# Graph-layer kernel: GpSimd's long operations moved in the first batches and issued in pieces of 256 columns

### What is the reference?

```python
def reference(x, adj, W, a, bias_a, bias_W, W1, bias, prelu_a):   # x 8x1024x128, adj 8x1024x1024
    h = relu(layernorm(x))
    XW = h @ W
    s_j, s_i = XW @ a[0, :128], XW @ a[0, 128:]
    den = exp(s_i[:, :, None] + s_j[:, None, :] + bias_a)
    num = adj @ den
    att = where(num != 0, den / where(num != 0, num, 1), 0)
    x = x + adj @ (att @ XW) + bias_W
    h = relu(layernorm(x))
    g = adj @ (h @ W1.T) + bias
    return x + where(g >= 0, g, prelu_a * g)
```

### Which lines change?

On GpSimd, every bias addition and every lower part is issued as two operations of 256 columns instead of one of 512. In the first batches GpSimd's bias addition of batch 1 waits for VectorE's column exponents of batch 1 instead of for g of batch 0, its second half stands behind the first root of batch 0, the second lower part of batch 0 waits for g of batch 1, the set-up of the bias stands behind it, and the bias additions of batch 3 stand between the lower parts of batch 1. ScalarE's set-up of the bias stands one centring later, and the turned sum of batches 1 and 3 is kept after a centring instead of before it. TensorE takes the first three chunks of batch 0's row sums before the column sums and the fourth right behind them; for batch 1 the fourth chunk stands before the turned sum, and the weighted sums stand ahead of one quarter of batch 0's product.

```diff
--- before.py
+++ after.py
@@ -44,6 +44,9 @@
 
     def half(h):
         return slice(HT * h, HT * (h + 1))
+
+    def quarters(h):
+        return (slice(HT * h, HT * h + HT // 2), slice(HT * h + HT // 2, HT * (h + 1)))
 
     shrink = H_SCALE ** -2.0
     halved = (0, B - 1)
@@ -280,13 +283,17 @@
             def add_bias(b, h):
                 pool.wait_ge(x_in[b % X_RING], 16 * (b // X_RING) + 16)
                 since(pool, x1_ready, 2 * (b - RING) + h + 1)
-                tt(xb_sb[b % RING][:, half(h), :], x_sb[b % X_RING][:, half(h), :],
-                   bw_sb.unsqueeze(1).broadcast_to((P, HT, F)), ALU.add).then_inc(xb_ready, 1)
+                for t in quarters(h):
+                    ins = tt(xb_sb[b % RING][:, t, :], x_sb[b % X_RING][:, t, :],
+                             bw_sb.unsqueeze(1).broadcast_to((P, HT // 2, F)), ALU.add)
+                ins.then_inc(xb_ready, 1)
 
             def lower_part(b, h):
                 s = b % RING
                 pool.wait_ge(hi_ready, 2 * b + h + 1)
-                tt(lo_sb[s][:, half(h), :], h2_sb[:, half(h), :], hi_sb[s][:, half(h), :], ALU.subtract).then_inc(lo_pool, 1)
+                for t in quarters(h):
+                    ins = tt(lo_sb[s][:, t, :], h2_sb[:, t, :], hi_sb[s][:, t, :], ALU.subtract)
+                ins.then_inc(lo_pool, 1)
 
             def set_up_bias():
                 copy = nc.gpsimd.tensor_copy
@@ -308,26 +315,27 @@
             variance1(1)
             add_bias(0, 1)
             e_parts(1)
-            pool.wait_ge(g_ready, 1)
+            pool.wait_ge(sj_ready, 4)
             add_bias(1, 0)
+            root2(0, 0)
             add_bias(1, 1)
-            set_up_bias()
-            root2(0, 0)
             root2(0, 1)
             lower_part(0, 0)
             variance1(2)
+            pool.wait_ge(g_ready, 2)
             lower_part(0, 1)
+            set_up_bias()
             e_parts(2)
             add_bias(2, 0)
             add_bias(2, 1)
             variance2(1)
             variance1(3)
             lower_part(1, 0)
+            add_bias(3, 0)
             lower_part(1, 1)
+            add_bias(3, 1)
             e_parts(3)
             variance2(2)
-            add_bias(3, 0)
-            add_bias(3, 1)
             for t in range(3, B):
                 at(variance1, t + 1)
                 pool.wait_ge(g_ready, t + 1)
@@ -650,11 +658,11 @@
             copy_sum(1)
             normalise(0, 1)
             upper_part(0, 1)
+            relu_centred(2)
             keep_turned(1)
-            relu_centred(2)
-            set_up_bias()
             row_exponentials(2)
             relu_centred(3)
+            set_up_bias()
             copy_product(0, 0)
             copy_product(0, 1)
             column_exponentials(2)
@@ -672,11 +680,8 @@
             copy_product(1, 1)
             copy_sum(3)
             for t in range(3, B):
-                if t == 3:
-                    keep_turned(t)
                 at(relu_centred, t + 1)
-                if t > 3:
-                    keep_turned(t)
+                keep_turned(t)
                 normalise(t - 1, 0)
                 upper_part(t - 1, 0)
                 normalise(t - 1, 1)
@@ -817,25 +822,23 @@
 
             set_up()
             pe.wait_ge(pick_ready, P // 32)
-            row_sums(0, range(0, 2))
+            row_sums(0, range(0, 3))
             column_sums(0)
+            row_sums(0, range(3, CHUNKS))
             turn_sum(0)
-            row_sums(0, range(2, CHUNKS))
             spread_projection(0)
             weighted(0)
 
-            row_sums(1, range(0, 1))
-            row_sums(1, range(1, 2))
-            row_sums(1, range(2, 3))
+            row_sums(1, range(0, 3))
             column_sums(1)
             for h in range(2):
                 product(0, h, range(0, HT), (0,))
+            row_sums(1, range(3, CHUNKS))
             turn_sum(1)
             product(0, 0, range(0, HT), (1,))
-            row_sums(1, range(3, CHUNKS))
+            weighted(1)
+            spread_projection(1)
             product(0, 1, range(0, HT), (1,))
-            spread_projection(1)
-            weighted(1)
             for part in range(2):
                 for h in range(2):
                     product(0, h, range(HT, T), (part,))
```

### What did one profiled run look like?

How to read it: one execution, slowest core, us unless ns; L and a number is a source line. 1 busy time by engine, 2 the same in 40 slices (tenths; PEclk the granted TensorE clock), 3 DMA queues, 4 the chain that set the end, 5 groups by cost and what they waited for, 6 DMA issues and landing times.

```text
span 143.9 us, 4514 instructions
## 1 busy us (share of the span) xinstructions
PE 120.6 (84%) x1624; PEld 80.8 (56%) x1624; DVE 117.0 (81%) x623; ACT 81.7 (57%) x219; POOL 88.1 (61%) x165
## 2 busy tenths in 40 slices
PE   0602682499997999979999999999999999999990
PEld 0302572236676844974398448844984497437880
DVE  2569589994998999689998999899989936995454
ACT  4165300578946913597299429943993459297150
POOL 0169665595568769969888978787878604550000
PEclk9999999999999599999999999999999999999999
DMA  4999999999969961999299999995999331203313
GB/s 128 422 430 428 421 419 402 427 417 421 367 221 424 426 266 30 376 419 418 83 335 372 418 353 344 371 421 203 362 375 420 132 150 68 82 0 146 125 46 125
DMA packets 7511, 42.43 MB, mean 295 GB/s; under 512 B 833, under 2 KB 1346, under 8 KB 3394
## 3 DMA queue, kind: packets, MB, share of 16 engines
q1 hardware_dynamic: 6624, 39.32, 68.5%
q10 hardware_dynamic: 866, 2.82, 5.0%
HBM read 37.95 MB, written 4.19 MB: 293 GB/s over the span
## 4 chain that ended last, share of the span: by engine, by line
PE 66%; DVE 16%; ACT 11%; DMA 3%; issue 2%; POOL 1%; ACTq 0%; DVEq 0%
PE GT L779 36%; PE Y L814 7%; ACT r_sb L565 6%; PE R L736 6%; PE Q L747 6%; DVE prod_sb L376 4%; PE S L756 3%; DMA x_sb<-x 3%; DVE x_sb L425 2%; DVE st_sb L367 2%; ACT h_sb L589 2%; PE Y L811 2%; DVE st_sb L432 2%; PE S L766 2%; PE S L762 1%
## 5 line engine op out<-in xcount | busy, mean ns | idle before, releaser
L779 PE MATMUL GT<-adj_sb,hi_sb 128*128 128x512 bf16 x120 | 32.4, 404 | 2.3 <-ACT hi_sb L596 2.3
L779 PE MATMUL GT<-adj_sb,lo_sb 128*128 128x512 bf16 x120 | 30.9, 388 | 0.0
L589 ACT ACTIVATE h_sb<-x_sb,nb_sb,rs_sb 128x128 f32<-128x128 f32 x64 | 26.2, 481 | 7.1 <-POOL nb_sb L271 7.1
L376 DVE SCALAR_TENSOR_TENSOR prod_sb<-r_sb,WA 128x128 f32<-128x128 f32 x128 | 27.9, 282 | 2.2 <-ACT r_sb L565 2.2
L289 POOL TENSOR_TENSOR lo_sb<-h_sb,hi_sb 128x512 f16<-128x512 f32 x14 | 16.2, 1158 | 11.6 <-ACT hi_sb L596 11.1
L565 ACT ACTIVATE r_sb<-x_sb,nm_sb 128x128 f32<-128x128 f32 x64 | 19.6, 389 | 5.9 <-DVE nm_sb L370 5.3
L283 POOL TENSOR_TENSOR xb_sb<-x_sb,rows_sb 128x512 f32<-128x512 f32 x16 | 20.9, 1314 | 1.7 <-DVE g_sb L414 1.7
L779 PEld LDWEIGHTS GT<-adj_sb,hi_sb 128*128 128x128 f16 x120 | 11.7, 99 | 17.4 <-issue 2.9
L736 PE MATMUL R<-e_sb,adj_sb 128*128 128x3 bf16 x512 | 14.9, 165 | 6.6 <-POOL e_sb L278 3.9
L779 PEld LDWEIGHTS GT<-adj_sb,lo_sb 128*128 128x128 f16 x120 | 11.5, 97 | 15.3 <-DVE lo_sb L455 0.4
L736 PEld LDWEIGHTS R<-e_sb,adj_sb 128*128 128x128 bf16 x512 | 14.3, 98 | 8.9 <-issue 8.4
(11 more groups left out here) (110 smaller groups left out, 170.1 us busy)
## 6 DMA issues: line engine op xcount, KB each, us to landing
adj_sb<-adj SPq DMA_DIRECT2D x32, 1024.0 KB, 11.5
x_sb<-x SPq DMA_DIRECT2D x8, 512.0 KB, 12.2
out<-out_sb ACTq DMA_DIRECT2D x5, 512.0 KB, 9.7
out<-out_sb SPq DMA_DIRECT2D x2, 512.0 KB, 2.6
out<-out_sb SPq DMA_DIRECT2D x1, 256.0 KB, 2.6
weights_sb<-weights ACTq DMA_DIRECT2D x1, 197.0 KB, 4.2
out<-out_sb SPq DMA_DIRECT2D x1, 128.0 KB, 1.9
out<-out_sb SPq DMA_DIRECT2D x2, 64.0 KB, 1.6
```

The lines of the kernel that those rows point to most:

```text
L376: ins = stt(prod_sb[:, u, :], r1_sb[b % X_RING][:, u, :], ROOT / 2.0, WA[:, i, :], ALU.mult, ALU.mult, accum_out=dots_sb[:, i, u:u + 1])
L589: ins = run(h2_sb[:, u, :], x1_sb[b % X1_RING][:, u, :], ACT.Relu, scale=rs2_sb[s][:, u:u + 1], bias=nb2_sb[s][:, u:u + 1])
L779: ins = mm(GT[:, h, :], (hi_sb, lo_sb)[part][b % RING][:, c, :], adj_hi[b % ADJ_RING][:, HT * h:HT * (h + 1), c, :], start=(c == 0 and par ...
```

### What were the times without the change?

| what | value |
|---|---|
| median of 3 runs | 146.9 us (146.82 to 151.23) |
| profiled execution | 146.22 us, span 143.9 us |
| TensorE matmul busy | 120.6 us (84%) |
| VectorE busy | 117.0 us (81%) |
| ScalarE busy | 81.7 us (57%) |
| GpSimd busy | 88.1 us (61%) |
| DMA | 42.43 MB, mean 295 GB/s |

### What happened to the run time?

The edit saved 2.6% of the run time.

The changed kernel took 143.12 us (median of 4 runs, 142.75 to 143.55) against 146.95 us: a ratio of 0.9743, 95% interval 0.9708 to 0.9778. Its profiled execution took 143.55 us with a span of 141.7 us, 2.2 us less than the span before. Ratios leave out executions that took over 1.5% longer than the fastest one of their kernel.

A forecast was written before the change was run, and what follows sets the result against it. TensorE, almost gapless after about 64.6 us, waits for a serial chain through other engines in the first four batches. Terms 1.1 + 0.8 + 0.4 + 0.5 = 2.8 us, taken as 2.5, gave 144.4 us, 8 in 10 between 142.6 and 146.4.

The forecast's parts named there:

- ScalarE's order: Later batches: centring batch 4 before turning removes an estimated 0.5 us of TensorE's 2.3 us of waits for upper parts.
- VectorE's stall: Batch 1's 8-element VectorE operation, 0.94 us against 0.17 us in batch 0, loses its wait for GpSimd's bias addition: 0.77 us less.
- Row sums of batch 0: TensorE, three chunks summed ahead of the column sums and the last right behind: row sums end about 1.1 us earlier.
- From there the shift carries through.: From batch 0's first product, expected near 27.1 us, TensorE is nearly continuous, so the 1.9 us shift lasts.
- Column weights: Earlier row sums of batch 1 bring VectorE's later work forward, which should remove TensorE's 0.41 us wait for column weights.
- The pieces of 256 columns: On GpSimd: they lengthen its work a little, off the path.
- The slower way: Batch 0's products broken by sums keep TensorE's clock low: about 5 us more, 149.4 us; slower by over 2% 0.06.
- the deduction of 0.3 us for the fourth chunk of batch 1: Batch 1's fourth chunk, read earlier, may arrive a few tenths late; the 2.8 us sum was taken as 2.5 us.

### Why was the prediction right about the direction and the main waits, and where its sizes missed?

The main cause of the gain is GpSimd's order in the first batches. One half of a bias addition, where there had been two halves and a set-up, now stands ahead of batch 0's first root, so GpSimd no longer holds up VectorE's column exponents, two operations of 8 elements. With TensorE's order put back, and GpSimd's order either new or old, and with no fall of the clock ahead of the products compared, GpSimd's old order delayed batch 0's first product by 0.82 us (29.04 against 28.22 us) and batch 1's product by 1.14 us (48.48 against 47.34 us). The 0.3 us beyond the first product fall where a step of batch 1's g took 0.62 us beside a lower part of GpSimd and TensorE waited 0.63 us for it. ScalarE's order in batch 3 is worth 0.95 us: with it put back alone, it took 14.81 us from batch 1's product to batch 2's, against 13.86 us with the new order, both at full clock. TensorE's order is worth about 0.4 us: with it put back alone, batch 2's column sums started at 43.03 instead of 42.60 us. The spans at a clock of 1.00 put the three in a like order: 142.3 us with GpSimd's order put back, 140.8 us with ScalarE's, 140.5 and 140.7 us with TensorE's.

- **VectorE's stall.** The prediction said that an 8-element operation of 0.94 us would fall back to 0.17 us because GpSimd's addition would wait until VectorE had passed: 0.77 us less. In the changed kernel it takes 0.17 us, and with GpSimd's order put back two such operations take 0.54 and 0.65 us. From its start to batch 0's first product it took 7.85 us before (21.12 to 28.97 us) and 7.04 us after (20.52 to 27.56 us), 0.81 us less. The wait itself was not needed for it: with GpSimd's waits put back and only its order kept, the addition ended at 20.32 us, 0.19 us ahead of the two operations, and they took 0.17 us each. In the kernel before, the operation ended at 22.06 us, 0.02 us after GpSimd's addition, while operations of VectorE with one input in PSUM took 0.28 us beside that addition and 0.28 us elsewhere. This is what the Trainium skill says in "SBUF — State Buffer", section "Who interferes with whom": an instruction of VectorE with two SBUF inputs contends with a GpSimd instruction that reads SBUF, and whichever comes second is blocked until the other ends. The traces here agree, at 0.02 us.
- **Row sums of batch 0.** The prediction gave 1.1 us for summing the fourth chunk earlier; it was 0.65 us (18.19 to 17.54 us for VectorE's reduction). The step that was mis-sized left out that chunk's arrival: TensorE now waits 0.53 us for it, at 16.94 us. So the first product came 1.41 us earlier and not 1.9 us.
- **"From there the shift carries through."** This step failed in part. Between the first product and the first projection 0.45 us of the 1.41 us were given back, most of it to the last adjacency chunk of batch 2, which landed at 40.94 us and for which TensorE waited 0.27 us; the prediction had put a late chunk into batch 1. The chain that ended last in the changed kernel's trace runs from 19.00 to 40.94 us through that transfer, so an even earlier first product should bring little more there; no run tried it. With TensorE's order alone put back the first product came 0.66 us late, and yet the first projection started at 41.54 us, no later than the 41.62 us of the changed kernel.
- **Column weights.** The 0.41 us wait ahead of batch 2's column sums was to go, and it went. With TensorE's order put back a wait of 0.33 us is there again.
- **ScalarE's order.** The prediction gave 0.5 us. With only this undone, TensorE again waited 0.82 us for batch 2's upper part, and the way from batch 1's product to batch 2's was 0.95 us longer. The term was too small, since it was taken as a share of a total of which another wait had been subtracted, 2.3 less 1.43, and nearly all of that remainder, 0.82 of 0.87 us, came at this one product.
- **The pieces of 256 columns** were forecast to be off the path. With whole operations the first product started at 27.22 us against 27.56 us, by as much earlier as TensorE had begun to sum an adjacency chunk of batch 0 (16.60 against 16.94 us), and the time was 143.66 us: the pieces gained nothing.
- **The slower way**, a clock that stays low because batch 0's product is broken up by sums, did not come in the changed kernel's trace: four lower-part matmuls took 1.07 us there. A part of it may be real: in four traces of variants with TensorE's new order (pieces undone, GpSimd's order undone, ScalarE's order undone, GpSimd's waits undone) a stretch with the granted clock at 0.5 instead of 1.00 began between 33 and 37 us, and none did in three traces with the old order (the kernel before and two variants). The changed kernel's trace, with the new order, has none there, so this is not shown.

The terms as measured in the traces add to 1.41 - 0.45 + 0.41 + 0.95 = 2.3 us, against a forecast of 2.5 us and a fall of the span of 2.2 us. That the sum came so near is in part luck: the row sums and the carrying through were each put 0.45 us too high, which the term for ScalarE, 0.45 us too low, and the deduction of 0.3 us for the fourth chunk of batch 1, for which TensorE did not wait, nearly made up for. The median fell by 3.8 us, to 143.12 us where 144.4 us was forecast, and so by over 2%, where within 2% had been held likelier. Of what was not forecast 0.4 us lie outside the span. That part is 1.8 to 2.1 us in all but one execution of the six variants, against 2.3 us before, so nothing undone in them brings it back, and why it fell is open. The rest comes with the spread of the executions: the changed kernel's trace is the slowest of its four, and the kernel before had spans of 143.6 to 148.3 us, the longer ones at lower mean clocks. Whether the change itself makes stretches at half clock rarer was not settled.

### What carries over to other kernels?

A long GpSimd operation can hold up a short VectorE operation that has two SBUF inputs and is due on the critical path, here by 0.77 us: look for operations of VectorE whose time is several times that of their twins and which end together with a GpSimd operation, and move the GpSimd operation out of their way rather than cutting it up. Cut into pieces but left in its place, it cost two such operations 0.54 and 0.65 us instead of 0.17 us each. When an earlier start is traced to the end, check the landing of the next loads at each mark; a shift that meets a load is lost there. Where TensorE's clock falls at places that differ between executions, compare kernels by stages ahead of the first fall: one fall cost about 1.3 us here, more than any of the three steps compared.

### What did the runs show of the hardware?

The half-clock stretches were not expected to vary as they did. Windows of TensorE (start and end us, length, busy us and matmuls, mean granted clock, share of DMA, GB/s) with ScalarE's order undone:

```profile
34.00:40.00 6.00, 6.00 (x38) 0.72 0.89 360
...
46.00:53.00 7.00, 6.95 (x56) 1.00 0.96 400
```

The same windows with TensorE's order undone:

```profile
34.00:40.00 6.00, 6.00 (x101) 1.00 0.95 369
...
46.00:53.00 7.00, 6.95 (x39) 1.00 0.93 386
```

In the first, the mean clock from 34 to 40 us is 0.72, at full busy time. The timeline of TensorE there:

```profile
34.91 1.91 PE L787 MATMUL GT<-adj_sb,lo_sb 128*128 128x512 bf16 x4
```

Four matmuls took 1.91 us at the low level, where the changed kernel took 1.07 us at the high one. What ran just before the fall were sums with three output columns and single small matmuls. The changed kernel ran the same operations in the same order there, and its mean clock from 34 to 40 us is 1.00, so what brings the fall is not shown. Also, the first eight products took 3.3 to 3.6 us in every trace, 0.41 to 0.45 us each, although the granted clock reads 1.00 there; later ones of the same size took 0.25 us (1.97 us for eight).
